# A four-layer graph network on one core: layer 1's wide lists and drops made around its first propagation, the first row keys put around the ranks' sums, and ranks weighed ahead of casts

**Profile.** The page is one execution under the profiler, slowest core; times in us unless marked ns, Lnnn a source line. Parts: engine busy times, 40 slices in busy tenths (PEclk is TensorE's granted clock), DMA queues, the critical chain, the costliest instruction groups (busy, mean ns, idle before and its releaser), DMA issues.

```text
span 2109.7 us, 28174 instructions
## 1 busy us (share of the span) xinstructions
PE 1513.9 (72%) x9733; PEld 917.6 (43%) x9733; DVE 1288.3 (61%) x2155; ACT 1060.6 (50%) x3380; POOL 1317.2 (62%) x1197
## 2 busy tenths in 40 slices
PE   1878678786869878786968868787877778682505
PEld 1444344453545535454545435354444445451303
DVE  1153765768485765858486666858476575848161
ACT  4444465645456474655556574644547564442313
POOL 2027875858757675867757575866747586776710
PEclk9888979897988978897987989788897978796656
DMA  3113333333233333333233333333233333112210
GB/s 115 61 37 86 63 75 47 86 46 80 36 68 65 53 83 44 81 37 100 37 60 74 52 83 45 81 35 88 49 50 81 44 81 38 22 27 27 27 12 5
DMA packets 106718, 120.45 MB, mean 57 GB/s; under 512 B 71503, under 2 KB 71695, under 8 KB 106511
## 3 DMA queue, kind: packets, MB, share of 16 engines
q0 software_dynamic: 36864, 37.82, 17.5%
q1 hardware_dynamic: 69646, 80.02, 12.1%
HBM read 109.30 MB, written 8.45 MB: 56 GB/s over the span
## 4 chain that ended last, share of the span: by engine, by line
DVE 35%; PE 29%; ACT 15%; POOL 8%; issue 7%; DMA 4%; DVEq 1%; POOLq 0%; SPq 0%; ACTq 0%
PE ps_tr L652 7%; ACT slots L501 7%; POOL slots L416 7%; PE ps_tr L772 5%; DVE slots L1080 5%; DVE lists L1232 4%; DMA adj_f<-in_adj 4%; DVE slots L1079 4%; PE ps_tr L660 4%; ACT adj_n L517 2%; ACT merged L509 2%; PE ps_key L737 2%; DVE slots L1087 2%; DVE slots L1088 2%; DVE stat_norm L1055 2%
## 5 line engine op out<-in xcount | busy, mean ns | idle before, releaser
L416 POOL DMA_INDIRECT slots<-h_rows,row_no x1152 | 1304.8, 1133 | 694.3 <-issue 359.0
L461 ACT ACTIVATE columns_t<-ps_tr 128x512 f32<-128x512 f32 x176 | 102.8, 591 | 426.5 <-PE ps_tr L660 276.1
L652 PE MATMUL ps_tr<-adj_t,y_mid 128*128 128x512 bf16 x1024 | 273.2, 409 | 35.5 <-ACT adj_t L461 19.6
L480 ACT ACTIVATE square<-x,stat_norm 128x64 f32<-128x64 f32 x512 | 170.6, 334 | 203.5 <-DVEq L1057 203.5
L501 ACT ACTIVATE slots<-slots,weight 128x64 f32<-128x64 f32 x896 | 218.3, 335 | 80.8 <-DVEq L1334 80.8
L517 ACT ACTIVATE adj_n<-adj_f 128x1024 f16<-128x1024 f32 x128 | 134.2, 1050 | 160.2 <-DMA adj_f<-in_adj 80.9
L1232 DVE MAX8 lists<-ps_key 128x8 f16<-128x1024 f32 x128 | 157.8, 1233 | 86.1 <-PE ps_key L741 74.6
L652 PEld LDWEIGHTS ps_tr<-adj_t,y_mid 128*128 128x128 bf16 x1024 | 98.0, 104 | 210.1 <-issue 135.1
L461 ACT ACTIVATE adj_t<-ps_tr 128x1024 bf16<-128x1024 f16 x128 | 119.3, 1034 | 48.6 <-PE ps_tr L624 48.6
L634 PE MATMUL ps_tr<-ident_f,h 128*65 128x128 f32 x128 | 31.1, 424 | 154.0 <-ACT h L490 154.0
L737 PE MATMUL ps_key<-select_t,dropped 128*128 128x512 bf16 x256 | 96.3, 465 | 62.0 <-DVEq L1164 57.6
(11 more groups left out here) (206 smaller groups left out, 2719.7 us busy)
## 6 DMA issues: line engine op xcount, KB each, us to landing
adj_f<-in_adj SPq DMA_DIRECT2D x128, 512.0 KB, 4.0
slots<-h_rows,row_no POOLq DMA_INDIRECT x1152, 3.2
x<-in_x SPq DMA_DIRECT2D x16, 256.0 KB, 3.0
h_rows<-h SPq DMA_DIRECT2D x16, 256.0 KB, 3.0
out<-x SPq DMA_DIRECT2D x16, 256.0 KB, 2.7
w_sb<-in_L_gnn_W SPq DMA_DIRECT2D x3, 32.0 KB
xc<-in_L_gnn_W SPq DMA_DIRECT2D x1, 64.0 KB
h_rows<-zeros SPq DMA_DIRECT2D x2, 32.0 KB, 1.5
```

The costliest lines, as they stand in the source:

```text
L416: pool.indirect_dma_start(out=slots[:, slot_of(par, s), t * C:(t + 1) * C], out_offset=None, in_=table[par][:, :], in_offset=bass.Indirect ...
L461: act.activation(dst, view, ACT.Copy, scale=scale).then_inc(tr_free, 1)
L480: last = act.activation(square[:, t * C:(t + 1) * C], x[g % 4][:, t * C:(t + 1) * C], ACT.Square, bias=less_mean[:, t:t + 1], accum_out=va ...
L652: nc.tensor.matmul(dst[:, :], top_halves(pair_of)[:, j, :], adj_t[g % 3][:, columns[j]], start=(j == 0 and not begun), stop=False)
```

**Old kernel.**

- time, median of 3 runs: 2114.93 us (2114.36 to 2115.14)
- profiled execution: 2111.4 us, span 2109.7 us
- granted TensorE clock, mean: 0.831 of full
- PE busy: 1513.9 us (72%)
- DVE busy: 1288.3 us (61%)
- ACT busy: 1060.6 us (50%)
- POOL busy: 1317.2 us (62%)
- chain that ended last: DVE 35%, PE 29%, ACT 15%, POOL 8%, issue 7%, DMA 4%

**Reference program.**

```python
h = relu(layernorm(x)); x = x + relu((d0 * (A + I) * d0) @ (h @ K0))              # layer 0
h = relu(layernorm(x)); x = x + cat(h, G h, G G h, G G G h) @ W.T + b              # layer 1, G = d (A + I) d
h = relu(layernorm(x)); adj_d = dilate(adj, mask)                                  # layer 2
agg = sum over tau in (.25, .5, .75) of w * quantile(neighbours' h by adj_d, tau)
x = x + (relu((h + agg) @ W1 + b1) @ W2 + b2) * mask
h = relu(layernorm(x)); x = x + adj @ (h @ W) + bias                               # layer 3
# dilate: a row with more than 10 neighbours loses every (m+1)//2-th of them, in both directions
```

**Change tried.** No work is added or removed; the program order of three engines changes. VectorE draws the wide rows' lists ahead of layer 1's first propagation `v1` and makes their drops behind it, finishes layer 1 and its norm ahead of layer 2's, and moves graph n's degrees and the start of its norm behind the row lists 4. TensorE makes row keys 0 and 1 ahead of the ranks' sums (`turned_sums`) and row key 2 behind them, row key 3 ahead of `turned_back("v3")`, and the MLP's rows behind that. ScalarE casts tiles 2 and 3 before the weighing, 4 and 5 behind the evictions of `v2`, 6 and 7 between those of the ranks' sums and the hidden layer; of the norms it takes layer 2's input, then layer 3's, then the next graph's layer 0's.

```diff
--- before.py
+++ after.py
@@ -85,8 +85,8 @@
     MISC = numbered(turns, [("c", "wide"), ("c", "hid.0"), ("c", "hid.1"), ("c", "mlp")])
     PROD = numbered(turns, [("b", "lin0"), ("b", "lin1"), ("b", "v1"), ("b", "v2"), ("b", "v3"), ("c", "lin3")])
     PARTS = numbered(turns, [("b", "v1"), ("b", "v2"), ("b", "v3"), ("c", "h3"), ("n", "h0")])
-    NORM = numbered(turns, [("b", "norm1"), ("n", "norm0"), ("c", "norm3"), ("b", "norm2")])
-    APPLY = numbered(turns, [("b", "norm1"), ("c", "norm3"), ("b", "norm2"), ("n", "norm0")])
+    NORM = numbered(turns, [("b", "norm1"), ("b", "norm2"), ("c", "norm3"), ("n", "norm0")])
+    APPLY = numbered(turns, [("b", "norm1"), ("b", "norm2"), ("c", "norm3"), ("n", "norm0")])
     RANKS = ((2, 1), (3, 3), (4, 5), (10, 2), (11, 4), (12, 6), (15, 7))
     WIDE_RANKS = 13
     WIDE_SUMS = 4
@@ -553,7 +553,7 @@
                 if b is not None:
                     norm_apply("norm1", b, h_rows[:, :, 0:C], h1_ready)
                     halves("h1", b, h1_t[:, :])
-                casts(2, 5)
+                casts(2, 4)
                 if c is not None:
                     weigh(c, 0, 4)
                 if b is not None:
@@ -565,32 +565,35 @@
                 if c is not None:
                     weigh_wide(c)
                     weigh(c, 6, 8)
-                casts(5, 8)
+                if b is not None:
+                    halves("v2", b, columns_t[:, :])
+                casts(4, 6)
+                if c is not None:
+                    from_tr("agg", c, columns_t[:, HALF:N], tr_bank("agg", c)[:, :])
+                casts(6, 7)
+                if c is not None:
+                    hidden(c, 0)
+                if b is not None:
+                    half_of("v3", b, 0, columns_t[:, :])
+                if c is not None:
+                    hidden(c, 1)
+                if b is not None:
+                    half_of("v3", b, 1, columns_t[:, :])
+                casts(7, 8)
                 if n is not None:
                     degree_roots(n)
                 if b is not None:
-                    halves("v2", b, columns_t[:, :])
+                    norm_spread("norm2", b)
+                if c is not None:
+                    norm_spread("norm3", c)
+                if b is not None:
+                    norm_apply("norm2", b, tiles(h2[b % 2]), h2_ready)
+                if c is not None:
+                    norm_apply("norm3", c, z, z_ready)
+                if b is not None:
+                    own_rows(b)
                 if n is not None:
                     norm_spread("norm0", n)
-                if c is not None:
-                    from_tr("agg", c, columns_t[:, HALF:N], tr_bank("agg", c)[:, :])
-                    hidden(c, 0)
-                if b is not None:
-                    half_of("v3", b, 0, columns_t[:, :])
-                if c is not None:
-                    hidden(c, 1)
-                if b is not None:
-                    half_of("v3", b, 1, columns_t[:, :])
-                if c is not None:
-                    norm_spread("norm3", c)
-                if b is not None:
-                    norm_spread("norm2", b)
-                if c is not None:
-                    norm_apply("norm3", c, z, z_ready)
-                if b is not None:
-                    norm_apply("norm2", b, tiles(h2[b % 2]), h2_ready)
-                    own_rows(b)
-                if n is not None:
                     norm_apply("norm0", n, y, y_ready)
                 if c is not None:
                     halves("h3", c, columns_t[:, :])
@@ -891,9 +894,14 @@
                         turned_half("v2", b, i, y_mid, low, begun=True)
                     loop_rows("v2", b)
                     turned_back("v2", "v2", b, both_ident, False)
+                    pe.wait_ge(dropped_ready, b + 1)
+                    row_keys(b, 0)
+                    row_keys(b, 1)
                 if c is not None:
                     turned_sums(c)
                 if b is not None:
+                    cross_drops(b)
+                    row_keys(b, 2)
                     own_weights("v3", b, DEPTH - 3)
                 if c is not None:
                     hidden_rows(c, 0)
@@ -904,17 +912,12 @@
                 if b is not None:
                     turned_half("v3", b, 1, y_mid, low, begun=True)
                     loop_rows("v3", b)
-                if c is not None:
-                    mlp_rows(c)
-                if b is not None:
-                    pe.wait_ge(dropped_ready, b + 1)
-                    row_keys(b, 0)
-                    turned_back("v3", "v3", b, both_ident, False)
-                    row_keys(b, 1)
-                    cross_drops(b)
-                    row_keys(b, 2)
                     count_over(b)
                     row_keys(b, 3)
+                    turned_back("v3", "v3", b, both_ident, False)
+                if c is not None:
+                    mlp_rows(c)
+                if b is not None:
                     row_keys(b, 4)
                     row_keys(b, 5)
                 if c is not None:
@@ -1339,38 +1342,41 @@
                     merge_rest(c)
                     dve.sem_inc(merged_ready, 1)
                 if b is not None:
+                    widest(listed[:, :], key_w[:, :], key_left)
                     propagate(b, "v1")
+                    wide_drops(b)
+                if c is not None:
+                    wide_parts(c)
+                if b is not None:
+                    propagate(b, "v2")
+                row_lists(0, 2)
+                if b is not None:
+                    wide_lists(b)
+                row_lists(2, 3)
+                if b is not None:
+                    flag_crowds(b)
+                    layer1_out(b)
+                    norm_begin("norm2", b)
+                if c is not None:
+                    add_mlp(c)
+                    norm_begin("norm3", c)
+                row_lists(3, 4)
+                if b is not None:
+                    norm_scale("norm2", b)
+                if c is not None:
+                    norm_scale("norm3", c)
+                row_lists(4, 5)
                 if n is not None:
                     degrees(n)
                     dve.wait_ge(x_loaded, (n + 1) * 16)
                     norm_begin("norm0", n)
-                if c is not None:
-                    wide_parts(c)
-                if b is not None:
-                    propagate(b, "v2")
-                    widest(listed[:, :], key_w[:, :], key_left)
-                    wide_drops(b)
-                if c is not None:
-                    add_mlp(c)
-                    norm_begin("norm3", c)
-                row_lists(0, 2)
-                if b is not None:
-                    layer1_out(b)
-                    norm_begin("norm2", b)
-                    wide_lists(b)
-                if c is not None:
-                    norm_scale("norm3", c)
-                row_lists(2, 3)
-                if b is not None:
-                    flag_crowds(b)
-                    norm_scale("norm2", b)
-                row_lists(3, 4)
+                row_lists(5, 6)
                 if c is not None:
                     dve.wait_ge(z_ready, c + 1)
                     split(z_mid, low_z)
                 if n is not None:
                     norm_scale("norm0", n, d0[n % 2])
-                row_lists(4, 8)
+                row_lists(6, 8)
                 if b is not None:
                     row_numbers(b)
                 if n is not None:
```

More of the change, by code:

```diff
@@ L567, in _ @@
                     weigh(c, 6, 8)
-                casts(5, 8)
-                if n is not None:
-                    degree_roots(n)
                 if b is not None:
                     halves("v2", b, columns_t[:, :])
-                if n is not None:
-                    norm_spread("norm0", n)
+                casts(4, 6)
                 if c is not None:
                     from_tr("agg", c, columns_t[:, HALF:N], tr_bank("agg", c)[:, :])
+                casts(6, 7)
+                if c is not None:
                     hidden(c, 0)
@@ L583, in _ @@
                     half_of("v3", b, 1, columns_t[:, :])
+                casts(7, 8)
+                if n is not None:
+                    degree_roots(n)
+                if b is not None:
+                    norm_spread("norm2", b)
                 if c is not None:
@@ L590, in _ @@
                 if b is not None:
-                    norm_apply("norm2", b, tiles(h2[b % 2]), h2_ready)
                     own_rows(b)
                 if n is not None:
+                    norm_spread("norm0", n)
                     norm_apply("norm0", n, y, y_ready)
@@ L906, in _ @@
                     loop_rows("v3", b)
+                    count_over(b)
+                    row_keys(b, 3)
+                    turned_back("v3", "v3", b, both_ident, False)
                 if c is not None:
@@ L909, in _ @@
                 if b is not None:
```

(8 more changed lines are left out.)

**Outcome.** The kernel needs nearly the same time, 0.32% less.

The changed kernel takes 2108.99 us (median of 13 runs, 2105.60 to 2114.04), the kernel before 2115.82 us beside it (14 runs, 2113.08 to 2117.82). The ratio is 0.9968, interval 0.9960 to 0.9976: faster by 0.32%. The profiled execution has a span of 2102.9 us against 2109.7, and a mean granted clock of 0.819 against 0.831.

What follows compares the result with a forecast made beforehand. No single engine was taken as full: a chain of waits changing hands between PE, ACT and DVE sets the turn. Terms -0.7, -1.3, +1.2, -0.9, -0.5, +2.0 gave -0.2 us a turn, -3 over 14 turns: 2112 us, range 2080 to 2142.

Steps and rivals of the forecast that it cites:

- The sums start 0.7 us sooner: Ahead of the ranks' sums: with casts behind the second propagation's evictions, the sums start near 1025.0 instead of 1025.73, -0.7 us.
- the earlier weighing gives 0.9: At the weighing, which a cast's load had held ahead of the next turn's eviction: -0.9 us on average.
- The sums gain 1.3 us: In the ranks' sums: PE has no idle time ahead of them, so they run faster, -1.3 us on average.
- Cross drops and key 2 cost 1.2: Behind the ranks' sums: the cross drops and row key 2 add 1.2 us a turn.
- the norms' path gives 0.5: From PE's own-row product to layer 3's first half: 18.6 us counted, against 19.05 before, -0.5 us.
- Layer 3's first half starts at the slow clock, +2.0: At layer 3's first half: PE idles some 9 us before it, eight matmuls take 3.57 us against 1.89, +2.0 with low part.
- -0.2 us a turn, over 14 full turns -3, so 2112 us: Whole kernel: the terms sum to -0.2 us a turn, -3 over 14 full turns, almost no change; chance of same 0.20.
- the slow clock through both halves: Slower rival at layer 3's halves and the row keys between: some +4 us instead of +2, 2140 us; chance of slower 0.39.
- the sums always fast with little lost in layer 3: Faster rival: sums always at full clock, under 1 us lost in layer 3, -2 us a turn, 2086 us; chance of faster 0.41.

**Why the prediction was right, and which terms it missed.**

**Main cause.** The gain comes from the adjacency casts. Before, ScalarE made the last three of them ahead of the evictions of v2, VectorE's degrees waited for them, and the wide parts and so the ranks' sums waited for the degrees. With the casts and the degrees moved alone, the kernel took 0.9765 of the time before (120.28 to 116.49 us a turn). With them put back in the changed kernel it took 1.0120. Most of that gain is lost again to TensorE's clock. The rest of the change moves work on PE and VectorE so that the row keys (the small products from which VectorE makes neighbour lists) are done well before layer 3's halves, where before they came just ahead of them. TensorE comes to the halves out of 7.0 to 7.9 us of idle time, and they take 8.87 us in place of 6.66. With 24 matmuls of no use put into that idle time the ratio fell from 0.9968 to 0.9791. Against the casts and degrees moved alone, a turn of the whole change is 2.70 us longer: 2.25 in the halves and 1.06 up to the sums, where two row keys now stand, the rest between and behind them.

**"The sums start 0.7 us sooner, and the earlier weighing gives 0.9": right in sum.** Together -1.6 were forecast and -1.79 measured; how the two share it was not measured apart. The reason given, the wait for the last cast, is what the two runs on the casts show.

**"The sums gain 1.3 us, since TensorE has no idle time ahead of them": right, measured -1.54.** Before, TensorE waited twice ahead of them in each of the 13 turns, 1.2 to 2.2 us for v2's eviction and 0.6 to 1.3 us for the wide parts. In nine turns the granted clock was then 0.50 to 0.53 over their first 3 us, and they took 10.0 to 11.5 us. In four it stayed at 1.00, and they took 8.6: such waits allow the slow level, and do not decide it alone. Now TensorE comes from its own products, and they take 8.6 in all turns. (The slow turn that the forecast read took 11.5 us, not 11.3, between the marks that give 8.6 in the fast one.) The row keys ahead of the sums are not needed for it: they took 8.61 us with the casts and degrees moved alone, and 8.60 with the keys put back behind v3.

**"Cross drops and key 2 cost 1.2, the norms' path gives 0.5": both terms were mis-sized, and this is the largest miss in a full turn.** Net +0.7 was forecast, +0.05 measured. From the end of the sums to the end of TensorE's own-row product a turn took 10.61 us before and takes 11.56 now, +0.95 and not +1.2. From there to layer 3's first half it took 19.32 us on average before and takes 18.42 now, -0.90 and not -0.5. The new path was counted well, 18.6 us. The old one was read in one turn, with 19.05 us, where other turns took up to 19.76.

**"Layer 3's first half starts at the slow clock, +2.0": right, measured +2.21.** The added matmuls show that the clock is the whole of it: the halves went back to 6.62 us, below the 6.66 of before. The Trainium skill, "TensorE: Matmul & The Clock Gate", in its section "Wait — 56ns, not 53.3ns?", gives 426.7 ns from one 512-column matmul to the next at 1.2 GHz and 215.7 ns at 2.4 GHz. The trace agrees within 6%: eight of them pass in 3.50 us at the slow level (1059.44 to 1062.94, 437 ns each) and in 1.82 us at the fast one (1066.02 to 1067.84, 228 ns each).

**"-0.2 us a turn, over 14 full turns -3, so 2112 us": this step missed in two ways that partly cancel, and that the total came so near is in part luck.** A full turn gained 1.09 us, and the 13 of them 14.2 us. But the first and last stretches of the run, which the forecast took as unchanged, were 3.9 and 3.5 us longer in the profiled executions. The 3.9 us at the start may be scatter: with the same program up to there, the kernel with the added matmuls took 3.7 us more again. With the casts and degrees moved alone the start grew by 11.2 us (240.9 to 252.1), beyond that scatter. Moved behind a row list, they hold back the next graph's norm, which stands on the chain there from 238.25, right behind the lists, while no sums wait for them yet. At the end the loss can be followed. In the last turn with row lists no next graph is cast, so there was no such wait to remove, and the costs are left, the keys ahead of the sums (they start at 62.9 us after the select, before at 61.2) and the slow halves: its last list ends at 113.1 us, before at 108.8. The measured 2108.99 us lies inside 2080 to 2142. Almost no change was forecast, -3 us; the kernel is faster by 6.8 us or 0.32%, clear of its interval. The two rival outcomes named beside it, the slow clock through both halves and the sums always fast with little lost in layer 3, each hold in half: the sums are always fast, and the slow clock ends with the first half and the key.

**What to carry to other kernels.**

When a change moves a wait, follow what the engine will do in the time that it now has free: TensorE's idle 7 to 8 us cost 2.2 us in the next burst, twice the net gain per turn. If independent matmuls exist, put them directly ahead of the burst on the critical path and not at the first place where they are ready. Count also the turns that fill and drain the pipeline: a change that helps only full turns can lose part of it there.

**What the runs showed that was not expected.**

Parts of one reordering added up almost exactly, though they share three engines: the casts and degrees moved alone gave -3.80 us a turn, all the rest without them +2.60, and both together -1.09. And matmuls whose result is never read made the kernel 1.8% faster: 24 of them, 6.83 us a turn, bought 2.54 us, since the time they took was TensorE's idle time.

The price of row keys depends on what stands around them far more than on their 1.0 us each. With row keys 0 to 2 and the cross drops put back behind v3, where they alternate with VectorE's lists over two banks, the way from the sums to layer 1's output grew by 8.7 us (14.34 to 23.01), the turn from 119.19 to 126.62 us, and the kernel took 2218.04 us. In part that is the clock: TensorE waited between the keys, the granted clock behind them was 0.50, and v3's turned-back product took 3.62 us in place of 1.95.
